# Table entries in groups of four, and score banks handed over singly, in a two-layer graph network on one core

## The chip, the core and the metric

The kernel runs on one core of one Trainium2 chip. The metric is the device time of one launch in microseconds (us). Five engines work side by side, each with its own stream of instructions: TensorE (PE in the profile, its weight loads PEld), VectorE (DVE), ScalarE (ACT), GpSimd (POOL) and SyncE (SP), which issues most transfers. They meet at semaphores: an instruction waits until a counter has a value, another one raises it when it is done.

## The reference

Two layers over 6250 nodes with 128 features and 100,000 edges, sorted by destination. The first layer weighs each edge by a score and averages over the edges of a source node; the second adds up relational messages. Cut to what matters here:

```python
h = maximum(layernorm(x), 0)
# first layer: 100 edge types, src and dst per edge
theta = maximum(emb[type] @ w1 + b1, 0) @ w2 + b2
score = (h@W)[src] @ a1 + (h[src]*cos(theta) + c_r) @ W_r @ a2 + (h@W)[dst] @ a3
e     = exp(-leaky_relu(score, 0.2))
local = segment_sum(e * (h@W)[dst], src) / segment_sum(e, src)
x = x + elu(local)
# second layer: 8 edge types
h = maximum(layernorm(x), 0)
x = x + segment_sum(relu(einsum(h, weight)[type8, src] + bias), dst)
```

The part of the score that belongs to the source node is a row of 100 numbers per node, one per edge type. It is precomputed into `table`; an edge picks its row by node and then its column by type.

## The kernel before, in words

Nodes lie in 49 windows of 128. The work on the first layer has three steps, and they overlap.

*Records.* Edges come sorted by destination. For chunks of 128 edges TensorE picks the rows of `table` by a one-hot matrix (`turn_marks`, `pick_rows`), ScalarE copies them out, and GpSimd scatters them, 128 rows by an indirect transfer, into `rows_d`, sorted by source window (L721). The edges are split into two parts of 55,000 and 45,000.

*Weighing.* Rows of `rows_d` are read back in blocks of 256 edges that belong to one source window each; `GB` = 3 blocks make a group, `CB` = 6 columns of 128 edges. Part 0 has 88 groups, part 1 has 75. Each of a turn's `KT` = 8 groups goes through a chain over all engines: SyncE loads its rows (`load_rows`), ScalarE subtracts the window's start (`relative`), VectorE (part 0) or GpSimd (part 1) makes the one-hot matrices (`one_hot`, L1092 and L734), TensorE transposes them (`turn_one_hot`, L1601), ScalarE copies them (`copy_one_hot`, L1353), TensorE gets the scores of all 100 types into banks 5 and 6 (`src_scores`, 18 products of 100 columns), VectorE picks the column of each edge's type (`score`: six picks at L1102, then `sc_b` and `lr_b`), ScalarE takes the exponential (`weight`, L1369), VectorE caps it (`cap`, L1115), ScalarE weighs the one-hot matrices with it (`weigh`, L1361), TensorE sums the weighted rows into bank 7 (`weighted_sums`), and VectorE adds the sums to the window's accumulator (`add_sums`, L1125).

The order on each engine is written out by `steps_of`, in which each call has a distance in groups: at step k VectorE adds group k-3, makes the one-hot of k+2 (part 0 alone), caps k-1 and scores k; TensorE transposes k+1, scores k and sums k-2; ScalarE weighs k-1. In part 0 every second step also carries a group of records of the other part (`mark_records` on VectorE, `pick_rows` on TensorE, L721 on GpSimd). Most steps stand in hardware loops of one turn.

*Which window?* A block's window and its first row are known only at run time. `make_table` (VectorE, L938) works them out into `wcol` and `ocol`, SyncE writes them to memory and loads them back as `tab_i["s"]` (row 0 first edges, row 1 windows) and `tab_w["s"]`. `entries` (L409 to L414) reads `count` of them into registers of one engine at L411, once a group on SyncE (L594), TensorE (L1607) and VectorE (L1120). The same helper reads 8 entries of `tab_i["d"]` for a group of records, and 4 entries of a third table, which lies in `table`, in the last stage of the kernel (L646, L1221).

Two semaphores govern banks 5 and 6: `b_got`, raised by the last product of a group, lets VectorE start on it; `b_lr`, raised by VectorE's last instruction of a group, lets TensorE write the next one.

Of the kernel before, what the change touches and what calls it, by code (L numbers as in the profile page):

```python
# [7 lines left out]
ENG = mybir.EngineType  # L8
# [4 lines left out]
ds = bass.ds  # L13

P = 128
N, D = 6250, 128
NW = -(-N // P)
LASTN = N - (NW - 1) * P
E = 100000
# [38 lines left out]
QB, GB, HB, HO, KT = 2, 3, 8, 4, 8  # L58
LOAD, NEAR, MARK, TURN, CAP, SUM, ADD = 5, 3, 2, 1, -1, -2, -3
CB = QB * GB  # L60
TAIL = P * QB
ROWS = (0, EDGES[0] + TAIL)
BLOCKS = tuple(-(-n // TAIL) + NW for n in EDGES)
GROUPS = (BOTH * KT, -(-BLOCKS[1] // GB))
ENTRY = (0, GROUPS[0] * GB)
assert GROUPS[0] * GB >= BLOCKS[0]
TURNS_B, REST_B = GROUPS[1] // KT, GROUPS[1] % KT
assert BOTH >= 3 and TURNS_B >= 3 and KT == 2 * HA == HB and 0 < REST_B <= KT + ADD and REST_B <= LOAD
assert FIRST * LEN[0] >= (2 * HA * GA + 1) * P and FROM[1] >= (4 * HA * GA + 1) * P

KD = -(-CHUNKS_D // P)
KS = tuple(-(-n * GB // P) for n in GROUPS)
ENTRIES_S = ENTRY[1] + P * KS[1]
GC, HC = 4, 4
WIDE = 2 * P
NWC = -(-N // WIDE)
# [14 lines left out]
def build(nc, x, src, dst, t100, t8, emb, w1, b1, w2, b2, c_r, W, W_r, a, w8, bias, out):  # L91
    with ExitStack() as ctx:
# [3 lines left out]
        def sem(name):  # L96
            return ctx.enter_context(nc.semaphore(name))
# [281 lines left out]
        p_one = sem("p_one")  # L379
        b_turned = sem("b_turned")  # L380
        b_oneT = sem("b_oneT")
        b_got = sem("b_got")
        b_lr = sem("b_lr")
        b_wg = sem("b_wg")
        b_cap = sem("b_cap")
# [103 lines left out]
        def _(sp):  # L489
# [87 lines left out]
            sp.dma_start(record_rows(1), rec_y[:, :, :].rearrange("p c f -> p (c f)")).then_inc(recs_out, 16)  # L577
            table_to_dram(2)
            sp.wait_ge(table_out, 96)
            load_table(2, tab_i["s"][:, ENTRY[1]:ENTRIES_S], tab_w["s"][:, ENTRY[1]:ENTRIES_S], P * KS[1])  # L580
            table_to_dram(3)
            sp.wait_ge(table_out, 128)
            sp.wait_ge(tables, 96)
# [7 lines left out]

            def load_rows(i, k):
                since(sp, b_sum, (i * KT + k) + 1 - HB)
                o = entries(ENG.SP, "s", 0, (i * KT + k) * GB, GB, E + PARTS * TAIL - TAIL)  # L594
                for b in range(GB):
                    sp.dma_start(rows_b[:, k, b, :, :], rows_d[ds(o[b], TAIL), :].rearrange(
                        "(p q) f -> p q f", q=QB)).then_inc(b_rows[k], 16)
# [61 lines left out]
        def _(pool):  # L659
# [6 lines left out]
                           allow_small_or_imprecise_dtypes=True).then_inc(iotas, 1)  # L666
            for t in range(PARTS):
                at = KD + sum(KS[:t])
                nc.gpsimd.iota(chunk_no[:, at:at + KS[t]], pattern=[[1, KS[t]]], base=0, channel_multiplier=KS[t],
                               allow_small_or_imprecise_dtypes=True).then_inc(iotas, 1)  # L670
            nc.gpsimd.memset(far[:, :], FAR)
            steps.link(nc.gpsimd.memset(farrec[:, :], FAR))
# [108 lines left out]
        def _(dve):  # L781
# [314 lines left out]
            def score(i, k):  # L1096

                p, g = k % 2, i * KT + k
                dve.wait_ge(b_got, g + 1)
                since(dve, b_wg, g - 1)  # L1100
                for c in range(CB):
                    last = v.scalar_tensor_tensor(junk_b[:, c, :], iota_c[:, 0:R], rows_b[:, k, c // QB, c % QB, C_TYPE:ROW],  # L1102
                                                  bank[5 + c // GB][:, (c % GB) * R:(c % GB + 1) * R],
                                                  ALU.is_equal, ALU.mult, accum_out=sel_b[:, p, c:c + 1])
                link(last)
                link(v.scalar_tensor_tensor(sc_b[:, p, :], sel_b[:, p, :], c_all[:, 0:1],  # L1106
                                            rows_b[:, k, :, :, C_A3].rearrange("p b q -> p (b q)"), ALU.add, ALU.add))
                v.scalar_tensor_tensor(lr_b[:, p, :], sc_b[:, p, :], 0.2, sc_b[:, p, :], ALU.mult, ALU.max).then_inc(b_lr, 1)  # L1108
# [8 lines left out]
            def add_sums(i, k):  # L1117

                g = i * KT + k
                w = entries(ENG.DVE, "s", 1, g * GB, GB, NW - 1)  # L1120
                dve.wait_ge(b_sum, g + 1)
                since(dve, b_added, g)
                for b in range(GB):
                    here = acc[:, ds(w[b], 1), :].rearrange("p o c -> p (o c)")
                    add = v.tensor_tensor(here, here, bank[7][:, b * ACC:(b + 1) * ACC], ALU.add)  # L1125
                    if b < GB - 1:
                        link(add)
                    else:
                        add.then_inc(b_added, 1)

            def steps_of(i, phase, ks=range(KT)):

                begin, end = ENTRY[phase] // GB, ENTRY[phase] // GB + GROUPS[phase]
                records = phase == 0 and not (isinstance(i, int) and not 0 <= i < BOTH - 1)
                steps.turn(i, 4 * KT + (3 * HA if records else 0), begin // KT + 1)
                for k in ks:
                    for d, make in ((ADD, add_sums), (MARK, one_hot), (CAP, cap), (0, score)):
                        to, slot = i + (k + d) // KT, (k + d) % KT
                        if (make is not one_hot or phase == 0) and (not isinstance(i, int) or begin <= to * KT + slot < end):
                            make(to, slot)  # L1140
                    if records and k % 2 == 0:
                        mark_records(ALONE + 1 + i, k // 2)
# [100 lines left out]
        def _(act):  # L1243
# [86 lines left out]
            def relative(i, k, phase):  # L1330

                p, g = k % 2, i * KT + k
                act.wait_ge(b_rows[k], 16 * GB * (i + 1))
                if isinstance(i, int) and i < BOTH:
                    since(act, b_one, g - 1)
                elif isinstance(i, int):
                    act.wait_ge(b_one, GROUPS[0])
                    since(act, p_one, g - 1 - GROUPS[0])
                elif phase == 0:
                    act.wait_ge(b_one, g - 1)  # L1340
                else:
                    act.wait_ge(p_one, g - 1 - GROUPS[0])
                for b in range(GB):
                    last = s.activation(rel_b[:, p, b, :], rows_b[:, k, b, :, C_SRC], ACT.Identity,  # L1344
                                        bias=tab_w["s"][:, ds(g * GB + b, 1)])
                last.then_inc(b_rel, 1)

            def copy_one_hot(i, k):

                g = i * KT + k  # L1350
                act.wait_ge(b_turned, g + 1)
                since(act, b_got, g - 1)
                s.copy(oneT_b[:, k % 2, :, :].rearrange("p j e -> p (j e)"), bank[4][:, :].bitcast(BF16)[:, 0:CB * P]).then_inc(b_oneT, 1)  # L1353

            def weigh(i, k):
# [14 lines left out]

            def steps_of(i, phase, ks=range(KT)):

                begin, end = ENTRY[phase] // GB, ENTRY[phase] // GB + GROUPS[phase]

                def valid(d, k):
                    return not isinstance(i, int) or begin <= i * KT + k + d < end
# [66 lines left out]
        def _(pe):  # L1443
# [160 lines left out]
            def src_scores(i, k):  # L1604

                g = i * KT + k
                w = entries(ENG.PE, "s", 1, g * GB, GB, NW - 1)  # L1607
                pe.wait_ge(b_oneT, g + 1)
                since(pe, b_lr, g)
                for c in range(CB):  # L1610
                    to = bank[5 + c // GB][:, (c % GB) * R:(c % GB + 1) * R]
                    for k2 in range(3):
                        last = mm(to, oneT_b[:, k % 2, c, :],
                                  table[:, ds(w[c // QB], 1), k2, T_S:TC].rearrange("p o c -> p (o c)"), k2 == 0, k2 == 2)
                last.then_inc(b_got, 1)

            def weighted_sums(i, k):

# [8 lines left out]

            def steps_of(i, phase, ks=range(KT)):

                begin, end = ENTRY[phase] // GB, ENTRY[phase] // GB + GROUPS[phase]  # L1630

                def valid(d, k):
                    return not isinstance(i, int) or begin <= i * KT + k + d < end
# [90 lines left out]
```

## Time and profile before

| what | us |
|---|---|
| median of 3 runs | 2870.18 (2867.28 to 2870.99) |
| profiled execution | 2872.3 |
| its span | 2870.5 |
| TensorE busy in it | 1755.5 (61%) |
| VectorE busy | 1591.8 (55%) |
| ScalarE busy | 908.3 (32%) |
| GpSimd busy | 1962.8 (68%) |

No engine is busy all the time, and the shares are means over stages. Sorting and the records of part 0 take the first 800 us, the weighing of both parts the next 890, the second layer the rest. Instructions that only set registers, wait or branch are left out of the busy time; where an engine stands still for one, the profile calls the idle time "issue".

### The profile page before, as it was taken

The page shows a single profiled execution, that of the slowest core. Times are in us where ns is not written, and L with a number is a line of the kernel's source. Part 1 is how long each engine was busy: PE and PEld are TensorE (multiplying, and loading weights), DVE is VectorE, ACT ScalarE, POOL GpSimd, SP SyncE. Part 2 cuts the span into 40 slices and gives each one's busy share as a digit, 9 for nine tenths or more (in the row PEclk, how much of TensorE's full clock was granted, in tenths as well). Part 3 has the DMA queues.
Part 4 walks back from the last instruction along what each step waited for, and adds up shares of the span by engine and source line. Part 5 has one row for each costly group of instructions (what it writes and reads, how often), then busy time and mean ns, then how long its engine had stood idle before and what let it go on. Part 6 is the DMA issues. An engine that isn't in the chain of part 4 may idle for free.

```text
span 2870.5 us, 60041 instructions
## 1 busy us (share of the span) xinstructions
PE 1755.5 (61%) x13156; PEld 1472.5 (51%) x13157; DVE 1591.8 (55%) x6202; ACT 908.3 (32%) x2495; POOL 1962.8 (68%) x2216
## 2 busy tenths in 40 slices
PE   2764544443468878787788839556565555555554
PEld 1542333333357767776666634355455555555554
DVE  6755211111157777776666677565655565556654
ACT  1621322222256666666777757200000000000000
POOL 0676677777777666665888860377777777777774
PEclk8866755565588999899999979777777777777776
DMA  3022222222244444443333325422222222222225
GB/s 82 24 50 63 47 53 54 53 52 52 52 130 110 106 106 105 110 109 85 81 96 95 93 68 240 151 55 54 55 54 55 54 55 54 55 55 54 55 54 78
DMA packets 388248, 219.26 MB, mean 76 GB/s; under 512 B 275425, under 2 KB 354181, under 8 KB 388005
## 3 DMA queue, kind: packets, MB, share of 16 engines
q1 hardware_dynamic: 335650, 112.14, 17.2%
q0 software_dynamic: 52480, 105.88, 13.4%
q14 instruction: 85, 0.70, 0.1%
q8 instruction: 33, 0.54, 0.1%
HBM read 133.75 MB, written 87.42 MB: 77 GB/s over the span
## 4 chain that ended last, share of the span: by engine, by line
PE 29%; issue 24%; DVE 21%; POOL 15%; DVEq 5%; SPq 2%; DMA 2%; ACT 1%; POOLq 0%; ACTq 0%
PE bank L1447 28%; POOL rows_d L721 14%; DVE onehots L1102 6%; DVE xs L1225 4%; DVEq L411 3%; DVE area L1125 3%; DVE onehots L1217 2%; DVE sc_b L1106 1%; DVEq L1125 1%; PE bank L1601 1%; SPq L503 1%; DVE work L999 1%; DVE cap_b L1115 1%; DVE work L1043 1%; DVEq L1225 0%
## 5 line engine op out<-in xcount | busy, mean ns | idle before, releaser
L721 POOL DMA_INDIRECT rows_d<-area,idx_a x832 | 860.1, 1034 | 343.5 <-issue 310.6
L772 POOL DMA_INDIRECT area<-msg_d,rec_c x808 | 763.2, 945 | 356.1 <-issue 351.2
L1447 PE MATMUL bank<-area,onehots 128*128 128x128 f32 x3232 | 580.8, 359 | 454.2 <-DVE onehots L1217 229.2
L1447 PEld LDWEIGHTS bank<-area,onehots 128*128 128x128 f32 x3232 | 552.3, 269 | 483.3 <-issue 479.2
L1447 PE MATMUL bank<-table,work 128*128 x5430 | 555.4, 240 | 98.5 <-DVE lr_b L1108 53.2
L1447 PEld LDWEIGHTS bank<-table,work 128*128 128x128 bf16 x5430 | 433.8, 103 | 221.7 <-issue 137.0
L1225 DVE TENSOR_TENSOR xs<-xs,bank 128x256 f32 x808 | 338.4, 419 | 229.2 <-PE bank L1447 116.4
L1361 ACT ACTIVATE onehots<-work,cap_b 128x128 f32<-128x128 bf16 x978 | 303.5, 390 | 163.3 <-DVE cap_b L1115 161.3
L1447 PE MATMUL bank<-xs,onehots 128*128 128x130 f32 x1956 | 287.7, 303 | 70.9 <-DVE area L1125 68.5
L1217 DVE TENSOR_SCALAR onehots<-table,rel_c 128x256 f32<-128x256 f32 x808 | 249.0, 369 | 145.8 <-PE bank L1447 135.5
L734 POOL TENSOR_SCALAR work<-iota_cb,rel_b 128x128 bf16<-128x128 bf16 x450 | 261.5, 600 | 78.1 <-issue 36.2
L1447 PEld LDWEIGHTS bank<-xs,onehots 128*128 128x128 f32 x1956 | 260.2, 211 | 88.4 <-issue 50.6
L1542 PE MATMUL bank<-identb,work 128*128 128x128 bf16 x832 | 87.1, 268 | 345.9 <-DVE work L1043 343.6
L1125 DVE TENSOR_TENSOR area<-area,bank 128x130 f32 x489 | 142.3, 291 | 230.2 <-issue 163.9
L1049 DVE COPY area<-rec_a 128x16 f32<-128x16 f32 x104 | 21.0, 202 | 445.6 <-DMA rows_d<-area,idx_a 442.9
L1102 DVE SCALAR_TENSOR_TENSOR onehots<-iota_c,xs,bank 128x100 bf16<-128x100 f32 x978 | 246.4, 315 | 11.7 <-PE bank L1447 11.3
L1542 PEld LDWEIGHTS bank<-identb,work 128*128 128x128 bf16 x832 | 68.2, 121 | 357.3 <-DVE work L1043 282.2
L1297 ACT COPY work<-bank 128x1024 bf16<-128x1024 bf16 x104 | 105.4, 1014 | 425.9 <-PE bank L1542 419.1
L1306 ACT COPY area<-bank 128x387 f32<-128x387 f32 (+1 forms) x312 | 129.0, 441 | 85.7 <-PE bank L1447 72.5
L1353 ACT COPY work<-bank 128x768 bf16<-128x768 bf16 x163 | 129.1, 792 | 82.2 <-PE bank L1601 80.2
L1043 DVE TENSOR_TENSOR work<-iota_cb,rel_a 128x1024 bf16<-128x1024 bf16 x104 | 127.4, 1225 | 5.6
L1344 ACT ACTIVATE rel_b<-xs,tab_w_s 128x2 f32<-128x2 f32 x489 | 109.7, 293 | 18.1 <-DMA xs<-rows_d 18.1
(213 smaller groups left out, 1428.5 us busy)
## 6 DMA issues: line engine op xcount, KB each, us to landing
xs<-rows_d SPq DMA_DIRECT2D x489, 132.0 KB
msg_d<-area SPq DMA_DIRECT2D x49, 512.0 KB, 2.6
rec_a<-rec_d SPq DMA_DIRECT2D x832, 2.5 KB
rows_d<-area,idx_a POOLq DMA_INDIRECT x832
rec_c<-rec_d SPq DMA_DIRECT2D x808, 2.5 KB
area<-msg_d,rec_c POOLq DMA_INDIRECT x808
out_x<-xs SPq DMA_DIRECT2D x1, 3072.0 KB
xs<-in_x SPq DMA_DIRECT2D x6, 448.0 KB, 6.3
```

What stands on the lines that cost most here:

```text
L721: nc.gpsimd.indirect_dma_start(out=rows_d[0:E + TAIL, :], out_offset=bass.IndirectOffsetOnAxis(ap=idx_a[:, j, c:c + 1], axis=0), in_=rows_ ...
L734: last = nc.gpsimd.tensor_scalar(one_b[:, k % HO, c, :], iota_cb[:, :], rel_b[:, k % 2, c // QB, c % QB:c % QB + 1], None, ALU.is_equal)
L772: nc.gpsimd.indirect_dma_start(out=msg_c[:, g, j, :], out_offset=None, in_=msg_d[:, :], in_offset=bass.IndirectOffsetOnAxis(ap=rec_c[:, g, ...
L1043: v.tensor_tensor(one_a[:, p, :, :], iota_cb[:, :].unsqueeze(1).to_broadcast([P, GA, P]), rel_a[:, p, :].unsqueeze(2).to_broadcast([P, GA, ...
L1102: last = v.scalar_tensor_tensor(junk_b[:, c, :], iota_c[:, 0:R], rows_b[:, k, c // QB, c % QB, C_TYPE:ROW], bank[5 + c // GB][:, (c % GB) ...
L1125: add = v.tensor_tensor(here, here, bank[7][:, b * ACC:(b + 1) * ACC], ALU.add)
L1217: last = v.tensor_scalar(one_c[:, g % (HC // 2), j, :], wide[:, :], rel_c[:, g, j:j + 1], None, ALU.is_equal)
L1225: link(v.tensor_tensor(here, here, bank[2 * g + j // 2][:, j % 2 * WIDE:(j % 2 + 1) * WIDE], ALU.add))
L1353: s.copy(oneT_b[:, k % 2, :, :].rearrange("p j e -> p (j e)"), bank[4][:, :].bitcast(BF16)[:, 0:CB * P]).then_inc(b_oneT, 1)
L1361: last = s.activation(onew_b[:, p, c, :], one_b[:, k % HO, c, :], ACT.Copy, scale=cap_b[:, p, c:c + 1])
L1447: return t_.matmul(o, l, r, start=start, stop=stop)
L1542: last = t_.transpose(bank[0][:, :].bitcast(BF16)[:, c * P:(c + 1) * P], one_a[:, j % 2, c, :], identb[:, :])
```

## The change

Each group of three blocks gets four entries in the table instead of three (`GS` = 4; the fourth is the first block of the next group and is not used). Every engine reads all four at once. The tables get longer: one partition of `make_table` now works out one group, so both tables have four columns instead of three and two.

Besides, `b_got` becomes two semaphores, one for each bank: VectorE starts its three picks of bank 5 when that bank is full, and waits for bank 6 ahead of its fourth. A new semaphore `b_picked`, raised by VectorE's third pick, lets TensorE write bank 5 for the next group; only bank 6 waits for `b_lr`.

```diff
+GS = 4
-ENTRY = (0, GROUPS[0] * GB)
+ENTRY = (0, GROUPS[0] * GS)
-KS = tuple(-(-n * GB // P) for n in GROUPS)
-ENTRIES_S = ENTRY[1] + P * KS[1]
+KS = (GS, GS)
+ENTRIES_S = ENTRY[1] + GROUPS[1] * GS
...
-                o = entries(ENG.SP, "s", 0, (i * KT + k) * GB, GB, E + PARTS * TAIL - TAIL)
+                o = entries(ENG.SP, "s", 0, (i * KT + k) * GS, GS, E + PARTS * TAIL - TAIL)
...
-                nc.gpsimd.iota(chunk_no[:, at:at + KS[t]], pattern=[[1, KS[t]]], base=0, channel_multiplier=KS[t],
+                nc.gpsimd.iota(chunk_no[:, at:at + GS], pattern=[[1, GS]], base=0, channel_multiplier=GB,
...
-                dve.wait_ge(b_got, g + 1)
                 since(dve, b_wg, g - 1)
                 for c in range(CB):
+                    if c % GB == 0:
+                        dve.wait_ge(b_got[c // GB], g + 1)
                     last = v.scalar_tensor_tensor(junk_b[:, c, :], iota_c[:, 0:R], rows_b[:, k, c // QB, c % QB, C_TYPE:ROW],
...
+                    if c == GB - 1:
+                        last.then_inc(b_picked, 1)
...
-                w = entries(ENG.DVE, "s", 1, g * GB, GB, NW - 1)
+                w = entries(ENG.DVE, "s", 1, g * GS, GS, NW - 1)
...
-                since(act, b_got, g - 1)
+                since(act, b_got[1], g - 1)
...
-                w = entries(ENG.PE, "s", 1, g * GB, GB, NW - 1)
+                w = entries(ENG.PE, "s", 1, g * GS, GS, NW - 1)
                 pe.wait_ge(b_oneT, g + 1)
-                since(pe, b_lr, g)
                 for c in range(CB):
+                    if c % GB == 0:
+                        since(pe, b_picked if c == 0 else b_lr, g)
...
-                last.then_inc(b_got, 1)
+                    if c % GB == GB - 1:
+                        last.then_inc(b_got[c // GB], 1)
```

On TensorE, in the loop of part 1, this stands between the transposes of one group and the first scores of another; `tab_i_s` is the table, ISA rows compute addresses. Before:

```order
L1601 MATMUL bank<-identb,work 128x128 x5
L411 ISA
L411 TENSOR_LOAD tab_i_s
L1447 ISA [waits b_lr,b_oneT]
L1447 MATMUL bank<-table,work 128x100
```

Now:

```order
L1607 MATMUL bank<-identb,work 128x128 x5
L414 ISA
L414 TENSOR_LOAD tab_i_s
L1453 ISA [waits b_picked,b_oneT]
L1453 MATMUL bank<-table,work 128x100
```

The load stands where it stood, and the wait behind it is for the third pick instead of for `lr_b`. A little further on the same engine, where the scores pass from bank 5 to bank 6, before:

```order
L1447 ISA
L1447 MATMUL bank<-table,work 128x100
L1447 ISA
L1447 MATMUL bank<-table,work 128x100
L1447 ISA
L1447 MATMUL bank<-table,work 128x100 x4
```

Now:

```order
L1453 ISA
L1453 MATMUL bank<-table,work 128x100
L1453 ISA
L1453 MATMUL bank<-table,work 128x100
L1453 ISA
L1453 MATMUL bank<-table,work 128x100
L1453 MATMUL bank<-table,work 128x100 [waits b_lr]
L1453 MATMUL bank<-table,work 128x100 x2
```

The tenth product of the eighteen has the wait for `lr_b` now; the products themselves stand as before. On VectorE, in the same loop, from the cap of one group to the load for the next additions (`onehots` and `sel_b` are what a pick writes), before:

```order
L1115 TENSOR_SCALAR cap_b<-wg_b 128x6 [waits b_onew,b_wg]
L1099 REGISTER_ALU
L1102 SCALAR_TENSOR_TENSOR onehots,sel_b<-iota_c,xs,bank 128x100 [waits b_wg,b_got]
L1102 SCALAR_TENSOR_TENSOR onehots,sel_b<-iota_c,xs,bank 128x100 x5
L463 REGISTER_ALU
L1106 SCALAR_TENSOR_TENSOR sc_b<-sel_b,c_all,xs 128x6 [waits vstep]
```

Now:

```order
L1121 TENSOR_SCALAR cap_b<-wg_b 128x6 [waits b_onew,b_wg]
L1105 REGISTER_ALU [waits b_wg]
L1106 SCALAR_TENSOR_TENSOR onehots,sel_b<-iota_c,xs,bank 128x100 [waits b_got0]
L1106 SCALAR_TENSOR_TENSOR onehots,sel_b<-iota_c,xs,bank 128x100 x2
L1106 SCALAR_TENSOR_TENSOR onehots,sel_b<-iota_c,xs,bank 128x100 [waits b_got1]
L1106 SCALAR_TENSOR_TENSOR onehots,sel_b<-iota_c,xs,bank 128x100 x2
L466 REGISTER_ALU
L1112 SCALAR_TENSOR_TENSOR sc_b<-sel_b,c_all,xs 128x6 [waits vstep]
```

One wait has come into the middle of the six picks, and the wait for `b_wg` has moved from the pick to the register instruction ahead of it. No row has changed its place.

## Rows read from the trace of the kernel before

**Rows 1.** Source view of L411: engine, operation, tile, count: duration ns min/median/max, starts.

```profile
L411 SPq TENSOR_LOAD <-table x202: 297/301/495, 1826.6 to 2822.9; - x101
L411 DVEq TENSOR_LOAD <-table x202: 339/343/361, 1842.1 to 2850.3; - x101
L411 SPq TENSOR_LOAD <-tab_i_s x163: 664/672/870, 800.7 to 1656.5; - x163
L411 PEldq TENSOR_LOAD <-tab_i_s x163: 763/776/918, 809.0 to 1675.9; - x163
L411 DVEq TENSOR_LOAD <-tab_i_s x163: 739/746/860, 825.2 to 1686.5; - x163
L411 PEldq TENSOR_LOAD <-tab_i_d x104: 587/593/727, 139.3 to 1313.6; - x104
```

**Rows 2.** Waits, 915 to 1310 us: who, releaser, us in total, times, longest.

```profile
DVE area L1125 <- issue: 72.8, 57, 4.2
...
DVE area L1125 <- PE bank L1447: 4.6, 5, 0.9
```

**Rows 3.** Timeline of VectorE, first stretch: start us, us, operation, [idle before].

```profile
1110.73 0.29 DVE L1125 TENSOR_TENSOR area<-area,bank 128x130 f32 x1 [4.11 <-issue]
...
1161.84 0.29 DVE L1125 TENSOR_TENSOR area<-area,bank 128x130 f32 x1 [4.07 <-issue]
```

**Rows 4.** Timeline of VectorE, second stretch: first additions of groups 68 apart.

```profile
1383.30 0.29 DVE L1125 TENSOR_TENSOR area<-area,bank 128x130 f32 x1 [0.81 <-issue]
...
1674.50 0.29 DVE L1125 TENSOR_TENSOR area<-area,bank 128x130 f32 x1 [0.82 <-issue]
```

**Rows 5.** Timeline of VectorE, one group of the second stretch.

```profile
1400.92 1.16 DVE L1125 TENSOR_TENSOR area<-area,bank 128x130 f32 x3 [1.01 <-issue]
...
1402.07 0.32 DVE L1102 SCALAR_TENSOR_TENSOR onehots<-iota_c,xs,bank 128x100 bf16<-128x100 f32 x1
...
1404.98 1.16 DVE L1125 TENSOR_TENSOR area<-area,bank 128x130 f32 x3 [0.92 <-issue]
```

**Rows 6.** Timeline of all engines, one period of the second stretch.

```profile
1408.71 3.48 POOL L734 TENSOR_SCALAR work<-iota_cb,rel_b 128x128 bf16<-128x128 bf16 x6 [0.96 <-issue]
...
1412.32 0.51 PE L1601 MATMUL bank<-identb,work 128*128 128x128 bf16 x6
...
1413.53 1.49 PE L1447 MATMUL bank<-table,work 128*128 x18 [0.70 <-issue]
...
1413.64 1.16 DVE L1125 TENSOR_TENSOR area<-area,bank 128x130 f32 x3 [0.92 <-issue]
...
1415.05 0.32 DVE L1102 SCALAR_TENSOR_TENSOR onehots<-iota_c,xs,bank 128x100 bf16<-128x100 f32 x1
1415.06 1.86 ACT L1361 ACTIVATE onehots<-work,cap_b 128x128 f32<-128x128 bf16 x6 [0.83 <-DVE cap_b L1115]
...
1417.12 0.60 POOL L734 TENSOR_SCALAR work<-iota_cb,rel_b 128x128 bf16<-128x128 bf16 x1 [0.72 <-issue]
```

**Rows 7.** Timeline of TensorE, two groups of the first stretch, and a sum before.

```profile
1131.21 2.52 PE L1447 MATMUL bank<-xs,onehots 128*128 128x130 f32 x12
...
1141.53 1.43 PE L1447 MATMUL bank<-table,work 128*128 x18 [0.70 <-issue]
...
1147.86 1.58 PE L1447 MATMUL bank<-xs,onehots 128*128 128x130 f32 x12 [0.57 <-DVE area L1125]
1149.28 2.78 PE L1447 MATMUL bank<-table,work 128*128 x24
...
1153.30 0.22 PE L1447 MATMUL bank<-table,work 128*128 x1 [0.74 <-issue]
```

**Rows 8.** Groups of GpSimd, 300 to 790 us: count, busy us, mean ns, idle.

```profile
L721 POOL DMA_INDIRECT rows_d<-area,idx_a x378 | 374.9, 992 | 115.2 <-issue 115.2
```

**Rows 9.** Timeline of VectorE in `make_table` for part 0: one column.

```profile
159.24 0.27 DVE L950 TENSOR_SCALAR_CACHE_REDUCE junkw<-cumblk,chunk_no 128x49 f32<-128x49 f32 x1
...
159.86 0.27 DVE L950 TENSOR_SCALAR_CACHE_REDUCE junkw<-cumblk,chunk_no 128x49 f32<-128x49 f32 x1
```

More of the change, by code:

```diff
@@ L71 @@
 KD = -(-CHUNKS_D // P)
-KS = tuple(-(-n * GB // P) for n in GROUPS)
-ENTRIES_S = ENTRY[1] + P * KS[1]
+KS = (GS, GS)
+ENTRIES_S = ENTRY[1] + GROUPS[1] * GS
+assert max(GROUPS) <= P and GB < GS
 GC, HC = 4, 4
@@ L381, in build @@
         b_oneT = sem("b_oneT")
-        b_got = sem("b_got")
+        b_got = [sem(f"b_got{b}") for b in range(2)]
+        b_picked = sem("b_picked")
         b_lr = sem("b_lr")
@@ L579, in _ @@
             sp.wait_ge(table_out, 96)
-            load_table(2, tab_i["s"][:, ENTRY[1]:ENTRIES_S], tab_w["s"][:, ENTRY[1]:ENTRIES_S], P * KS[1])
+            load_table(2, tab_i["s"][:, ENTRY[1]:ENTRIES_S], tab_w["s"][:, ENTRY[1]:ENTRIES_S], GROUPS[1] * GS)
             table_to_dram(3)
@@ L1131, in steps_of @@
             def steps_of(i, phase, ks=range(KT)):
-                begin, end = ENTRY[phase] // GB, ENTRY[phase] // GB + GROUPS[phase]
+                begin, end = ENTRY[phase] // GS, ENTRY[phase] // GS + GROUPS[phase]
                 records = phase == 0 and not (isinstance(i, int) and not 0 <= i < BOTH - 1)
@@ L1344, in relative @@
                     last = s.activation(rel_b[:, p, b, :], rows_b[:, k, b, :, C_SRC], ACT.Identity,
-                                        bias=tab_w["s"][:, ds(g * GB + b, 1)])
+                                        bias=tab_w["s"][:, ds(g * GS + b, 1)])
                 last.then_inc(b_rel, 1)
@@ L1371, in steps_of @@
             def steps_of(i, phase, ks=range(KT)):
-                begin, end = ENTRY[phase] // GB, ENTRY[phase] // GB + GROUPS[phase]
+                begin, end = ENTRY[phase] // GS, ENTRY[phase] // GS + GROUPS[phase]
                 def valid(d, k):
@@ L1628, in steps_of @@
             def steps_of(i, phase, ks=range(KT)):
-                begin, end = ENTRY[phase] // GB, ENTRY[phase] // GB + GROUPS[phase]
+                begin, end = ENTRY[phase] // GS, ENTRY[phase] // GS + GROUPS[phase]
                 def valid(d, k):
```

## The prediction, made before the changed kernel ran

> **What bounds the kernel now.** The change touches only the two stretches that weigh the edges of the first layer, 88 groups in the first and 75 in the second. I read, in this order: the register loads of the helper `entries` (L411), the table of waits of the first stretch, VectorE's order of time there, TensorE's, then all engines in one period of the second stretch.
>
> The loads come first because no busy time holds them: they are sequencer work, and show only as idle time "issue" of their engine. A load of 3 entries of `tab_i_s` takes 746 ns on VectorE, 776 on TensorE's queue, 672 on SyncE. The stage at the end loads 4 entries at once, each set starting at a multiple of 4 entries, in 343 ns on VectorE and 301 on SyncE; 8 entries of `tab_i_d` take TensorE 593 [rows 1]. Fewer entries cost more here: a count of 4 or 8 is cheaper than 3.
>
> First stretch: VectorE's one idle time that counts is "issue" ahead of its additions (72.8 us in 395), nearly all of it this load; it waits 4.6 us for TensorE [rows 2]. So VectorE is the bound. One turn of eight groups takes 1161.84 - 1110.73 = 51.11 us, which includes one stop of some 4 us at the loop's end [rows 3].
>
> Second stretch: GpSimd makes the one-hot matrices here, and 68 groups take 1674.50 - 1383.30, 4.28 us each [rows 4]. Inside a turn of the loop the period is 4.24, and three cycles lie close together. VectorE alone: 1404.98 - 1400.92 = 4.06, with no wait but its load [rows 5]. TensorE alone: transposes to scores 1.21 with the load between (1412.32 to 1413.53), scores 1.49 [rows 6], sums 1.42 (1147.86 to 1149.28, where nothing held what came next [rows 7]): 4.12. The third runs through four engines: GpSimd's one-hot 3.48, to the transposes 0.13, one period, 1.21 to the scores, 1.52 until VectorE picks (1415.05), 2.91 until its next additions (1402.07 to 1404.98), 1.42 to ScalarE's weighing (1413.64 to 1415.06), that 1.86, and 0.20 to GpSimd's next start [rows 5, 6]. The sum is 12.73 us and one period. GpSimd has four slots, so this is worth four periods: 12.73 / 3 = 4.24, just what is seen. That cycle binds; TensorE and VectorE are 0.1 and 0.2 behind it.
>
> **The change part by part.**
>
> *The load of 4 entries.* The same instruction with another count, and a start at a multiple of 16 bytes. VectorE: I take 343 ns, 403 less; the row is the same engine with the same count. TensorE has no row of 4: from above the 593 of 8 entries, from below half of that, 297; SyncE's ratio 301/672 on 776 gives 348, and I take 345, 0.43 less. Nothing hides VectorE's load in the first stretch, so all of it is saved, unless another engine takes over: 88 x 0.403 = 35.5 us, a turn of 47.9. Who is next? TensorE's pair of groups runs from 1141.53 to 1153.30, 11.77; without its wait of 0.57 for VectorE and with two shorter loads it needs 10.34 or so. Three of eight sums run at half the rate, 2.52 against 1.58 [rows 7], and a turn is then 4 x 10.34 + 3 x 0.94 = 44.2. GpSimd's scatter takes 490 / 378 = 1.30 us a piece where it never waits [rows 8], 32 of them 41.5 us. Both stay under 47.9, but a pair with a slow sum (11.3) is over VectorE's 11.77 - 0.81 = 10.96. If TensorE cannot catch up, two such pairs a turn cost 0.35 each, 11 turns 8 us. The term is 27 to 35.5; I take all.
>
> By the Trainium skill, Runtime: NRT & Kernel Launch, section Instruction fetch mechanics, such a load costs about 200 ns per register, in bulk too; 4 entries would then be dearer than 3. The trace has 593 ns for eight, 74 a register, against it; what the rule would make of the time is the third rival.
>
> *The two banks one by one.* TensorE may write bank 5 for the next group after VectorE's third pick instead of after `lr_b`; VectorE may start after 9 of 18 matrix products. In the first stretch VectorE never waits for them: nothing there. In the second it takes up to half of TensorE's 1.49, 0.7, out of the four-engine cycle. Nothing of the order on either engine moves; VectorE has one wait more in the middle of its picks and one less outside. If that wait broke the overlap of two picks, it would cost what a dependent addition waits at most: three take 1.16 [rows 6], one 0.29 [rows 3], so (1.16 - 0.87) / 2 = 0.14; and nothing at least, as a pick with two met waits starts where the additions end, 1400.92 + 1.16 to 1402.07 [rows 5]. I take nothing, the nearer row; 0.14 would cost 163 x 0.14 = 23 us in full.
>
> Second stretch, the new periods: VectorE 4.06 - 0.40 = 3.66; TensorE 4.12 - 0.43 = 3.69; the cycle (12.73 - 0.40 - 0.43 - 0.70) / 3 = 3.73, or 3.97 with nothing from the banks. Three cycles within 0.07 of each other don't run undisturbed: I take 3.77, and 0.04 for the loop's end, as now: 3.81. So 75 x (4.28 - 3.81) = 35 us; bounds 75 x 0.59 = 44 (3.69) and 75 x 0.27 = 20 (4.01).
>
> *The tables.* Each further column of a table costs two linked reductions, 159.86 - 159.24 = 0.62 us [rows 9]. The first table gets one; VectorE then waits for a scatter anyway. The second gets two, 1.24, ahead of the scatter's restart. I count 1.2; from below zero, if the transfers behind it are late anyway; from above 1.9. The transfers of the tables grow by some kilobytes ahead of long waits: nothing. ScalarE's bias columns and SyncE's loads only move in the table; SyncE saves 0.37 a group and is not waited for.
>
> **Sum.** The profiled execution took 2872.3 us, 1.8 around its span, 2.1 over the median of the runs. 2872.3 - 35.5 - 35 + 1.2 = 2803.0; by the median 2801.
>
> **Rivals.**
> 1. *Another cycle takes over*, TensorE at half rate in the first stretch (27) and the four-engine cycle without help of the banks in the second (20): 2870 - 47 + 1 = 2824. For it: the cycles lie within 0.3 us of each other. Against: TensorE's 44.2 against 47.9 a turn. It lies in my range; beyond it only if TensorE's load stays near 593 as well, about 2835.
> 2. *The load doesn't get shorter*, because 746 ns is the price of a sequencer's read in these crowded stretches and 343 that of a calm one. Only the banks remain: the cycle 12.03 / 3 = 4.01, under VectorE's 4.06 and TensorE's 4.12; 4.28 to 4.16 gives 75 x 0.12 = 9 us, 2862. Against: TensorE loads 8 entries in 593 in the very same stretch.
> 3. *Slower: the price is by the register.* 746 / 3 = 249 each; the fourth adds 249 ns on VectorE, 88 x 0.249 = 22 us in the first stretch, as nothing covers it. In the second TensorE would need 4.12 + 0.26 = 4.38 where the cycle has 4.24 now: 75 x 0.14 = 10 us. 2870 + 22 + 10 + 1 = 2903. It decides from the point where a load of 4 takes over 746. For it: only the row of 3. Against: both rows of 4, the row of 8.
> 4. *More than forecast*: 3.66 a group and the loop's end hidden, 46 us: 2870 - 35.5 - 46 = 2788 or a few below.
>
> **How the numbers follow.** Forecast 0.74, rival 1 outside my range 0.10, rival 2 0.06, rival 3 0.04, more than forecast 0.06. Range: the terms' bounds, 2870 - 35.5 - 44 = 2790 and 2870 - 27 - 20 + 2 = 2825; some of the wait's 23 us, where VectorE binds, and the fourth rival's edge make it 2788 to 2830. Less than 0.2%, 5.7 us, can't be told from no change. Forecast, rivals 1, 2 and 4 are faster by more than that, but rival 2 only where the banks give two thirds of the 9 us: faster 0.94, same 0.02, slower 0.04.
>
> **What would show it.** Loads of `tab_i_s` at 343 ns on VectorE and 300 to 400 on TensorE's queue, else rivals 2 or 3. Idle time ahead of the additions 0.5 us instead of 0.9. A turn of the first stretch at 47.9; 49 or more with VectorE's additions released by TensorE means rival 1. Second stretch at 3.8 a group; at 4.0, with GpSimd still idle 0.5 us or more between one-hots, the banks gave nothing. VectorE's first pick starting before TensorE's eighteenth product ends shows that they did. I am wrong if the loads shorten and a turn stays at 51.

## The result, and the profile after

The changed kernel takes 2800.95 us (median of 4 runs, 2799.45 to 2811.35) against 2870.59 of the kernel before; the ratio of the runs is 0.977, with a 95% interval of 0.974 to 0.979. Timed once more beside the experiments it took 2805.07 (0.979, 0.977 to 0.981). The forecast was 2801, so the sum came out. Its terms did not all: below, two of them are smaller than forecast, and one resource that was waved through, GpSimd, now holds VectorE up.

The register loads after the change, by engine (duration in ns: least, median, largest), to be set beside [rows 1]:

```profile
L414 SPq TENSOR_LOAD <-tab_i_s x163: 297/301/504, 798.0 to 1597.6; - x163
L414 PEldq TENSOR_LOAD <-tab_i_s x163: 330/334/402, 806.1 to 1614.6; - x163
L414 DVEq TENSOR_LOAD <-tab_i_s x163: 339/344/523, 821.5 to 1624.4; - x163
```

746 became 344 on VectorE, 776 became 334 on TensorE, 672 became 301 on SyncE: the forecast's 343, 345 and 301.

First stretch, VectorE's additions of groups 22 and 70, six turns apart, which answer to [rows 3]:

```profile
952.59 0.29 DVE L1131 TENSOR_TENSOR area<-area,bank 128x130 f32 x1 [0.40 <-issue]
...
1245.23 0.29 DVE L1131 TENSOR_TENSOR area<-area,bank 128x130 f32 x1 [0.40 <-issue]
```

A turn is (1245.23 - 952.59) / 6 = 48.77 us, and 48.49 in the second profile; 51.11 before, 47.9 forecast. The tables of waits of this stretch (engine, line, what it waited for, total us, times, longest) show why. Of the table of before [rows 2], GpSimd's row:

```profile
POOL rows_d L721 <- issue: 132.3, 248, 4.1
```

And after the change:

```profile
POOL rows_d L724 <- issue: 72.9, 239, 0.3
...
DVE area L1131 <- issue: 56.6, 62, 4.0
...
DVE area L1052 <- DMA rows_d<-area,idx_a: 5.5, 8, 1.1
```

Look at the largest single wait, not at the sum. GpSimd now has 239 pauses ahead of its scatters and none is longer than 0.3 us, the step from one scatter to the next: it never stands idle. VectorE has a new row: some 0.7 us in nearly every turn it waits for a scatter to have left (L1052). That is nearly all that parts the turn from the 47.9 of VectorE alone: GpSimd has become a bound beside it.

Second stretch, groups 90 and 158, which answer to [rows 4]:

```profile
1352.45 0.29 DVE L1131 TENSOR_TENSOR area<-area,bank 128x130 f32 x1 [0.28 <-issue]
...
1612.97 0.29 DVE L1131 TENSOR_TENSOR area<-area,bank 128x130 f32 x1 [0.42 <-issue]
```

260.52 / 68 = 3.83 us a group, 3.81 forecast. That the banks pass one by one is seen in one group of TensorE and VectorE:

```profile
1437.66 1.44 PE L1453 MATMUL bank<-table,work 128*128 x18 [0.25 <-issue]
...
1438.62 0.32 DVE L1106 SCALAR_TENSOR_TENSOR onehots<-iota_c,xs,bank 128x100 bf16<-128x100 f32 x1
...
1439.10 0.32 DVE L1106 SCALAR_TENSOR_TENSOR onehots<-iota_c,xs,bank 128x100 bf16<-128x100 f32 x1
...
1439.34 0.31 DVE L1106 SCALAR_TENSOR_TENSOR onehots<-iota_c,xs,bank 128x100 bf16<-128x100 f32 x1
```

The first pick starts at 1438.62, while the eighteen products run until 1437.66 + 1.44 = 1439.10. From the third pick to the fourth, across the new wait, it is 0.24 us as between any two: the wait costs nothing.

### The profile page after: what moved, and what is told of

Same layout as the page of the kernel before. It is cut to its first block, busy times and chain, and to the rows that moved or that the text cites. A ratio compares the mean times of both kernels' runs of the same rounds, so it can differ in the third digit from the quotient of the medians.

```text
span 2809.5 us, 59979 instructions
## 1 busy us (share of the span) xinstructions
PE 1717.9 (61%) x13156; PEld 1434.4 (51%) x13157; DVE 1589.5 (57%) x6214; ACT 908.7 (32%) x2495; POOL 2011.8 (72%) x2216
## 4 chain that ended last, share of the span: by engine, by line
PE 25%; issue 24%; DVE 22%; POOL 17%; DVEq 4%; DMA 3%; SPq 2%; ACT 2%; POOLq 0%; ACTq 0%
PE bank L1453 24%; POOL rows_d L724 16%; DVE onehots L1106 6%; DVE xs L1231 4%; DVE area L1131 3%; DVE onehots L1223 3%; DVEq L414 2%; DMA rows_d<-area,idx_a 1%; DVE sc_b L1112 1%; POOL work L737 1%; ACT onehots L1367 1%; DVE cap_b L1121 1%; DVEq L1131 1%; SPq L506 1%; DVEq L1231 1%
## 5 line engine op out<-in xcount | busy, mean ns | idle before, releaser
L724 POOL DMA_INDIRECT rows_d<-area,idx_a x832 | 908.6, 1092 | 280.1 <-issue 249.6
L1453 PE MATMUL bank<-area,onehots 128*128 128x128 f32 x3232 | 575.0, 356 | 460.3 <-DVE onehots L1223 229.1
L1453 PEld LDWEIGHTS bank<-area,onehots 128*128 128x128 f32 x3232 | 546.0, 265 | 490.0 <-issue 485.7
L1453 PE MATMUL bank<-table,work 128*128 x5430 | 543.2, 235 | 31.2 <-issue 28.2
L1453 PEld LDWEIGHTS bank<-table,work 128*128 128x128 bf16 x5430 | 420.0, 100 | 152.2 <-issue 63.2
L1453 PE MATMUL bank<-xs,onehots 128*128 128x130 f32 x1956 | 271.1, 291 | 93.4 <-DVE area L1131 92.7
L1453 PEld LDWEIGHTS bank<-xs,onehots 128*128 128x128 f32 x1956 | 243.6, 200 | 106.7 <-issue 70.4
L1052 DVE COPY area<-rec_a 128x16 f32<-128x16 f32 x104 | 21.0, 202 | 449.4 <-DMA rows_d<-area,idx_a 447.1
```

The lines of the kernel that those rows point to most:

```text
L724: nc.gpsimd.indirect_dma_start(out=rows_d[0:E + TAIL, :], out_offset=bass.IndirectOffsetOnAxis(ap=idx_a[:, j, c:c + 1], axis=0), in_=rows_ ...
L1453: return t_.matmul(o, l, r, start=start, stop=stop)
```

## The experiments

*turn* is one of eight groups in the first stretch (groups 22 to 70, divided by 6), *period* one group in the second (90 to 158, divided by 68), both from the profiled execution. Ratios are against the kernel before on the same chip.

| kernel | median us | ratio (95%) | turn | period |
|---|---|---|---|---|
| before | 2865 to 2871 | | 51.18 | 4.28 |
| changed kernel | 2800.95 | 0.977 (0.974 to 0.979) | 48.77 | 3.83 |
| after_again | 2805.07 | 0.979 (0.977 to 0.981) | 48.49 | 3.83 |
| loads_only | 2815.36 | 0.982 (0.979 to 0.984) | 48.63 | 3.96 |
| banks_only | 2866.00 | 0.999 (0.998 to 1.000) | 51.12 | 4.26 |
| count4 | 2889.98 | 1.008 (1.006 to 1.010) | 52.10 | 4.45 |
| dve3 | 2859.97 | 0.998 (0.997 to 0.999) | 51.11 | 4.27 |
| pe3 | 2806.03 | 0.979 (0.977 to 0.981) | 47.88 | 3.96 |
| no_load | 2757.17 | 0.962 (0.960 to 0.963) | 44.56 | 3.81 |
| by_column | 2804.11 | 0.977 (0.975 to 0.979) | 49.58 | 3.82 |
| early4 | 2768.92 | 0.967 (0.965 to 0.968) | 45.84 | 3.79 |
| early3 | 2809.64 | 0.981 (0.979 to 0.983) | 47.73 | 4.09 |
| unrolled | 2779.20 | 0.970 (0.968 to 0.972) | 46.58 | 3.75 |
| early_unrolled | 2772.16 | 0.968 (0.966 to 0.970) | 45.73 | 3.74 |

### The same kernel again

> The changed kernel once more. Its profiled execution took 2811 us where its three other runs took 2799 to 2801, so this run says which of the two its profile shows here. If the 10 us belong to that one execution, the new profile has a span near 2799, a first stretch with a turn of eight groups at 48.7 us or below, and a second stretch at 3.83 us a group. If they belong to profiling as such, the span is again near 2809.

The span is 2803.0 and the other runs 2804.75 to 2810.47: the 2811 belonged to one execution, and not to profiling, as an execution without a profile took 2810 here. The turn is 0.3 us shorter, the period the same. Runs of one kernel spread by up to 12 us, so a difference below that is read from the stretch concerned, not from the total.

### The two parts alone

Loads only takes the new table and loads and leaves the semaphores:

```diff
-        b_got = [sem(f"b_got{b}") for b in range(2)]
-        b_picked = sem("b_picked")
+        b_got = sem("b_got")
...
+                since(pe, b_lr, g)
                 for c in range(CB):
-                    if c % GB == 0:
-                        since(pe, b_picked if c == 0 else b_lr, g)
```

> Four entries a group as in the changed kernel, the old two semaphores for the banks. Theory: the loads alone make the first stretch, so a turn of eight groups is the same as in the changed kernel (48.7 us), and GpSimd's scatters follow one another without a pause there. In the second stretch the four-engine cycle keeps the whole of TensorE's scores: (12.73 - 0.83) / 3 = 3.97, with the loop's end 4.01 a group where the changed kernel has 3.83; 75 x 0.18 = 13 us slower than the changed kernel, about 2814. Rival: the banks bring nothing once both loads are short; 3.83 a group and 2801.

2815, 48.63 and 3.96, near the theory's 2814, 48.7 and 4.01; the changed kernel is 10 us faster in the same series, for 13 forecast. Banks only is the reverse edit, on the kernel before.

> Three entries a group as before, the two banks handed over one by one. Theory: the first stretch stays at 51.1 us a turn; in the second VectorE's 4.06 and TensorE's 4.12 bind in place of the cycle, 4.16 a group with the loop's end, 75 x 0.12 = 9 us under the kernel before: 2861. Rival: the banks carry the gain of the second stretch, about 3.85 a group and 2838.

2866: 2.8 us under the 2868.8 of its own series, by an interval that reaches 1.000. The period fell by 0.03 where the theory took 0.12 off. So the parts don't add: the banks bring 0.03 a group alone and 0.12 behind the loads (3.96 to 3.83). What stands in their way alone is VectorE, here in one group:

```profile
1434.26 0.29 DVE L1129 TENSOR_TENSOR area<-area,bank 128x130 f32 x1 [0.94 <-issue]
...
1438.48 0.29 DVE L1129 TENSOR_TENSOR area<-area,bank 128x130 f32 x1 [0.92 <-issue]
```

4.22 from addition to addition, and the profile lists no wait between but that for its load (0.92 to 0.94). The run dve3 below bears it out: with the banks as here and TensorE's load short, VectorE's long load alone keeps the period at 4.27.

### Is it the count or the start?

One number in three loads of the kernel before:

```diff
-                w = entries(ENG.DVE, "s", 1, g * GB, GB, NW - 1)
+                w = entries(ENG.DVE, "s", 1, g * GB, GB + 1, NW - 1)
```

> The kernel before with one number changed in its three loads: each reads 4 entries instead of 3, still from starts 3 entries apart, so that only every fourth start lies on 16 bytes; tables and banks as before. Theory: the count alone decides. Loads of about 343 ns on VectorE, 334 on TensorE, 301 on SyncE whatever the start, and the time of the kernel with only the loads changed, near 2814. Rival: the start on 16 bytes is needed. Three loads of four then stay near 746 ns, a quarter of the gain is left, about 2856.

The theory fell, and the rival with it, which had no price above 746. The loads, and two groups of VectorE beside each other in the second stretch:

```profile
L411 SPq TENSOR_LOAD <-tab_i_s x163: 302/868/1050, 795.8 to 1671.6; - x163
L411 PEldq TENSOR_LOAD <-tab_i_s x163: 333/1001/1166, 804.0 to 1691.9; - x163
L411 DVEq TENSOR_LOAD <-tab_i_s x163: 346/965/1179, 820.0 to 1702.6; - x163
```

```profile
1392.55 1.16 DVE L1125 TENSOR_TENSOR area<-area,bank 128x130 f32 x3 [1.04 <-issue]
...
1396.09 0.29 DVE L1125 TENSOR_TENSOR area<-area,bank 128x130 f32 x1 [0.42 <-issue]
```

Group 92 starts at entry 276, a multiple of 4: idle 0.42. Group 91, at 273, has 1.04. It is so throughout: every fourth load is short, the others take 965 ns, more than three entries did, and the kernel is slower than before. The next run asks the converse, a start on 16 bytes with three entries, on VectorE alone:

```diff
-                w = entries(ENG.DVE, "s", 1, g * GS, GS, NW - 1)
+                w = entries(ENG.DVE, "s", 1, g * GS, GB, NW - 1)
```

> The changed kernel, but VectorE reads 3 entries again, now from starts 4 entries apart. Theory: a load goes entry by entry unless it takes four from a start on 16 bytes; VectorE's load is back at about 750 ns, VectorE binds the first stretch at 51.1 us a turn (11 x 2.5 = 27 us) and the second at 4.10 a group (75 x 0.27 = 20 us): about 2850 beside 2803 of the changed kernel. Rival: the start on 16 bytes alone makes a load short; 343 ns and 2803.

```profile
L414 PEldq TENSOR_LOAD <-tab_i_s x163: 330/335/504, 803.6 to 1665.4; - x163
L414 DVEq TENSOR_LOAD <-tab_i_s x163: 742/747/877, 818.9 to 1677.6; - x163
```

747 ns; turn and period are back at those of before, and the total is 6 us under the 2865.94 of its series. The price was right, the theory's 4.10 and 2850 were too low. So it takes both. The prices fit a simple count: four entries from a start on 16 bytes go in one read, anything else is paid entry by entry. VectorE: 344 for one read, 747 for three, 965 for four, 202 and 207 for each further one. TensorE: 334, 776, 1001, so 221 and 222; its eight entries in 593 [rows 1] fit two reads of four.

By the Trainium skill, Runtime: NRT & Kernel Launch, section Instruction fetch mechanics, a load into registers costs about 200 ns a register, in bulk too. These runs agree for each further entry where a load isn't made of fours on 16 bytes (202 to 222), and differ where it is (344 for VectorE's four, 593 for TensorE's eight).

### Whose load matters?

TensorE reads three again, VectorE and SyncE four:

> The changed kernel, but TensorE reads 3 entries again (775 ns). Theory: in the first stretch GpSimd's scatters bind, and TensorE has room, 44.2 + 8 x 0.43 = 47.6 us a turn against 48.6, so the turn stays at 48.6; the second stretch goes back to TensorE's 4.12 to 4.20 a group, 75 x 0.35 = 26 us: about 2829. Rival: TensorE with its slow sums is what holds the first stretch at 48.6 us; then the turn grows by one or two us for each slow pair, over 50, and the time is over 2845.

2806: no slower than the changed kernel, and the mechanism was over-priced. The second stretch lost 0.13 a group (some 10 us), not 0.35; the first gained 0.6 to 0.9 us a turn, which nobody expected. Its 47.88 is the forecast's 47.9 for VectorE alone: VectorE's table of waits has no row for a scatter there. TensorE's order of time in the second stretch shows where 0.35 shrank:

```profile
1483.48 0.50 PE L1607 MATMUL bank<-identb,work 128*128 128x128 bf16 x6
1484.57 1.41 PE L1453 MATMUL bank<-table,work 128*128 x18 [0.59 <-issue]
1485.94 1.58 PE L1453 MATMUL bank<-xs,onehots 128*128 128x130 f32 x12
1487.82 0.51 PE L1607 MATMUL bank<-identb,work 128*128 128x128 bf16 x6 [0.31 <-POOL work L737]
```

With the long load, transposes to scores takes 1.09 here, scores 1.37, sums 1.57 (the next transposes stand ready at 1487.51): 4.03, and it then waits 0.31 for GpSimd; other steps are shorter, 3.96 in the mean. With dve3 beside it: VectorE's load carries nearly the whole change, and TensorE's next to nothing in the total. SyncE's was not tried alone.

### What bounds the first stretch now?

VectorE's load is left out there, and its sums go to three fixed windows instead:

```diff
-                w = entries(ENG.DVE, "s", 1, g * GS, GS, NW - 1)
+                w = entries(ENG.DVE, "s", 1, g * GS, GS, NW - 1) if phase else None
...
-                    here = acc[:, ds(w[b], 1), :].rearrange("p o c -> p (o c)")
+                    here = acc[:, ds(w[b], 1) if phase else slice(b, b + 1), :].rearrange("p o c -> p (o c)")
```

> The changed kernel without VectorE's load in the first stretch: its sums go to three fixed windows, so the accumulator of the first part is wrong; everything else is as it was. Theory: GpSimd binds the first stretch, 32 scatters of 1.22 us and 0.30 between them, 48.6 us a turn, and the turn stays there. Rival: VectorE still binds; without 0.4 us in each of eight groups the turn falls to about 45.4, and the time by 11 x 3.2 = 35 us to 2768.

2757 and a turn of 44.56: the rival's way, and further than its 2768 and 45.4. My theory fell in this form, and so would a plain "VectorE binds", since GpSimd is idle in neither kernel. GpSimd's scatters as a group (count, busy us, mean ns, idle ahead), the kernel before, the changed one, the one without the load:

```profile
L721 POOL DMA_INDIRECT rows_d<-area,idx_a x224 | 239.0, 1067 | 120.5 <-issue 120.5
```

```profile
L724 POOL DMA_INDIRECT rows_d<-area,idx_a x225 | 273.9, 1217 | 68.6 <-issue 66.2 <-DVE idx_a L1053 2.4
```

```profile
L724 POOL DMA_INDIRECT rows_d<-area,idx_a x224 | 243.0, 1085 | 68.3 <-issue 68.3
```

The idle time of the last two is 0.30 a scatter, all of it the step between two. 32 x (1.217 + 0.305) = 48.7 and 32 x (1.085 + 0.305) = 44.5: GpSimd's time is the turn in both, but one scatter has no fixed price.

The edit also took out more than eight loads. Two rows of this run's table of waits:

```profile
DVE area L1052 <- DMA rows_d<-area,idx_a: 33.9, 24, 2.7
DVE area L1131 <- issue: 2.5, 6, 0.4
```

The changed kernel stands still for 3.6 to 4.0 us ahead of one addition in each turn; here no such idle time is longer than 0.4. VectorE's jump back to the start of its loop, which stands there, takes 0.2 us in place of 2.8 to 3.1, and the loop has 278 rows of the trace a turn in place of 319; that its length decides was not tried. So VectorE now waits 33.9 us in some seven turns for scatters, and the 4.2 us of this run are not the price of its loads alone.

GpSimd and VectorE in the changed kernel show what changes the price of a scatter:

```profile
1076.55 0.97 POOL L724 DMA_INDIRECT rows_d<-area,idx_a  x1 [0.30 <-issue]
1077.82 1.68 POOL L724 DMA_INDIRECT rows_d<-area,idx_a  x1 [0.30 <-issue]
1079.81 0.97 POOL L724 DMA_INDIRECT rows_d<-area,idx_a  x1 [0.30 <-issue]
1081.09 1.79 POOL L724 DMA_INDIRECT rows_d<-area,idx_a  x1 [0.30 <-issue]
```

```profile
1077.70 0.96 DVE L1095 TENSOR_TENSOR work<-iota_cb,rel_b 128x768 bf16<-128x768 bf16 x1
...
1080.80 1.23 DVE L1046 TENSOR_TENSOR work<-iota_cb,rel_a 128x1024 bf16<-128x1024 bf16 x1
```

The scatter of 1077.82 starts 0.12 into VectorE's one-hot and ends 0.84 after that ends (1078.66 to 1079.50); the one of 1081.09 ends 0.85 after the other wide operation (1082.03 to 1082.88). The two others take 0.97. From 840 to 1240 us, 98 of 264 scatters start under one of these two operations, and each ends 0.84 or 0.85 after it; the other 166 take 0.97 to 0.99, also where such an operation begins while they run. In the kernel before, GpSimd paused now and then, and 48 of 256 start so. A scatter that starts under such an operation is held until it is over. To test that the operation is the cause, VectorE makes the matrices by columns, in operations with one matrix and one number per row:

```diff
-                v.tensor_tensor(one_b[:, k % HO, :, :], iota_cb[:, :].unsqueeze(1).to_broadcast([P, CB, P]),
-                                rel_b[:, k % 2, :, :].rearrange("p b q -> p (b q)").unsqueeze(2).to_broadcast([P, CB, P]),
-                                ALU.is_equal).then_inc(b_one, 1)
+                for c in range(CB):
+                    last = v.tensor_scalar(one_b[:, k % HO, c, :], iota_cb[:, :], rel_b[:, k % 2, c // QB, c % QB:c % QB + 1],
+                                           None, ALU.is_equal)
+                last.then_inc(b_one, 1)
```

> The changed kernel, but VectorE makes the one-hot matrices of the first stretch and of the records column by column, six and eight operations that read one matrix and one number per row, in place of one operation that reads two operands of full width. Theory: GpSimd's scatter is held up while VectorE runs the wide two-operand operation (0.95 and 1.22 us); without it no scatter takes over 1.1 us, their mean falls from 1.22 to about 0.98, and GpSimd needs 32 x 1.28 = 41 us a turn. Then VectorE binds again: with equal cost of the one-hots 47.1 to 47.9 us a turn, 8 to 16 us under the changed kernel; if each column costs 0.24 us, as the picks do, the turn gets 6 us longer instead. Rival: the scatters are slow in this stretch for the memory's sake (transfers of 110 GB/s against 54 ahead of it); then their mean stays at 1.22.

```profile
L724 POOL DMA_INDIRECT rows_d<-area,idx_a x214 | 208.0, 972 | 121.4 <-issue 121.4
```

No scatter is held (0.97, the longest 1.01) and GpSimd is idle again, with transfers as dense as before (110 GB/s against 113): shown, the hold is VectorE's wide two-operand operation. Its width and its second operand went together, so which of the two it takes is not shown. The time did not fall, as the columns cost VectorE 0.1 more for six and 0.2 more for eight, and VectorE took over at 49.6 a turn.

By the Trainium skill, SBUF — State Buffer, section "SBUF: two separate sides", VectorE and GpSimd share a pair of memory ports as an exclusive lock: a VectorE operation with two inputs from SBUF, against a GpSimd operation that reads SBUF, keeps the other out for the whole instruction if it starts first. The rows agree for an operation of VectorE that starts first (ends 0.84 and 0.85 behind, none held by columns). The 34 that began while a scatter ran took the same 0.95 and 1.23 as the others.

### Does the load have to be paid at all?

VectorE's load for the next group is issued a step ahead: in the first stretch right behind the one-hot operation, in the second behind the sixth pick; the first group of a turn keeps its own. First on the changed kernel, then with three entries on the kernel before.

```diff
+            def windows_of(i, k):
+                return entries(ENG.DVE, "s", 1, (i * KT + k) * GS, GS, NW - 1)
...
+                        if place(k, MARK):
+                            one_hot(*place(k, MARK))
+                        load_next()
```

> The changed kernel with VectorE's load of four entries moved ahead, in seven of a turn's eight groups: in the first stretch it stands behind the one-hot operation of the step before (0.95 us), in the second behind the sixth pick of the step before. Theory: a load begins about 0.1 us after the instruction ahead of it began, so a long operation covers it; the idle time ahead of the additions falls from 0.45 to 0.1 in the first stretch, and VectorE gives GpSimd the turn of the run without a load, 44.4 us, some 45 with the one load left: 11 x 3.6 = 40 us. Second stretch: VectorE under 3.5, GpSimd's one-hots 3.48 and 0.14 bind, 3.7 a group, 75 x 0.13 = 10 us. About 2753. Rival: GpSimd holds the first stretch at 48.6 and the load is only moved; 2790 to 2803.

> The kernel before (three entries, banks as before) with VectorE's load moved ahead in the same way. Theory: where a load is covered its count costs nothing: 0.75 us lies under the one-hot of 0.95, the first stretch falls to some 45 us a turn as with four entries. In the second stretch a sixth pick of 0.3 covers a part alone, and TensorE's load stays: 4.15 a group. 2868 - 11 x 6 - 75 x 0.13 = 2792. Rival: the count costs its price wherever the load stands; 2850 and more.

One step of VectorE in early4 (the load is no row of it):

```profile
1081.33 0.95 DVE L1095 TENSOR_TENSOR work<-iota_cb,rel_b 128x768 bf16<-128x768 bf16 x1
1082.19 0.16 DVE L1123 TENSOR_SCALAR cap_b<-wg_b 128x6 f32<-128x6 f32 x1
...
1084.08 0.17 DVE L1116 SCALAR_TENSOR_TENSOR lr_b<-sc_b 128x6 f32<-128x6 f32 x1
1084.27 0.29 DVE L1136 TENSOR_TENSOR area<-area,bank 128x130 f32 x1
```

The additions start 0.02 after `lr_b` ends, and nothing is late behind the one-hot: the load is covered. 2769, 32 to 36 us under the changed kernel, and no run that does the whole work is faster. It missed its 2753 because the turn stopped at 45.8 and the period at 3.79. Early3 came to 2810 where 2792 was forecast: even three entries at 747 ns, covered, win 56 us without any new table. Its turn of 47.73 still holds one open load and the longer ones of TensorE; which of these keeps it from 45 was not tried.

The last two write out VectorE's loops, `for i in range(1, BOTH - 1): steps_of(i, 0)` in place of the hardware loop, and the same in the second stretch:

> The changed kernel with VectorE's two hardware loops of the weighing written out turn by turn (9 and 8 turns); the other engines keep theirs. Theory: VectorE's stop of 3.3 us ahead of the load once a turn is the loop's jump back; code in a row has none, and VectorE and GpSimd together set the turn: 48.6 - 3.3 = 45.3 us, and 0.6 us in each turn of the second stretch: 2803 - 36 - 5 = 2762. Rival: GpSimd's scatters set the turn by themselves; the stop is taken up elsewhere, the turn stays over 48 us, 2800.

> Both of these, on top of the changed kernel. Theory: VectorE is then far below GpSimd in the first stretch, and GpSimd's scatters alone set it: 32 x (0.97 + 0.30) = 41 us a turn and what is held up behind VectorE's wide operations, 42 to 44.4 as in the run without a load; the second stretch 3.65 a group: about 2740. Rival: each of the two hides the other's gain, and it is no faster than the better one of them.

2779, where 2762 was forecast: the stop at the turn's end is the loop's, and 1.9 to 2.2 of its 3.3 us come out. The rest moved: VectorE's waits in that kernel have

```profile
POOL rows_d L724 <- issue: 57.9, 190, 0.3
...
DVE area L1052 <- DMA rows_d<-area,idx_a: 22.1, 24, 2.0
```

Ahead of GpSimd's scatters nothing is longer than 0.3, and VectorE waits for them, 22 us in under six turns. Both edits together, 2772, are no faster than early4 (45.73 against 45.84 a turn): the rival's case. Whichever way VectorE is made faster, GpSimd and the hold it suffers stop the turn between 44.6 and 46.6. How many scatters start under a wide operation, and how early in it (mean 1.22 us a scatter in the changed kernel, 1.12 in early4, 1.08 without the load), follows from how the two engines fall against each other; what sets it was not settled.

## Why the prediction was right, and where it was not

*The price of the load*: right in size on all three engines. Its reason was half of it: "another count, and a start at a multiple of 16 bytes" went together in one clause, and "fewer entries cost more" was read from rows in which count and start differ at once. The third rival's price by the register was called contradicted by the row of eight; count4 and dve3 show that it holds for every load but fours on 16 bytes. It was right to keep it as a rival: with the table left as it was, its slower case happened (2890).

*First stretch, 35.5 us*: this step failed in one term. "GpSimd's scatter takes 1.30 us a piece where it never waits, 32 of them 41.5" was read from 300 to 790 us [rows 8], where the mean is 0.99 and 46 of 378 scatters are held. In the stretch itself one takes 1.21 to 1.22 and 0.30, together 1.52, so GpSimd needs 48.5 to 48.7, over VectorE's 47.9, which itself was right (pe3). A row of the kernel before already had a mean of 1.067 there. From first to last addition the stretch went from 531.5 to 501.4 and 502.3 us: 29 to 30, within the 27 to 35.5 given, but by another engine than the TensorE of the bound. (The sums that the bound calls "at half the rate" took 2.52 for 1.58, at a granted clock of 0.62 in the mean; the term used the measured 0.94.)

*Second stretch, 35 us*: 3.83 for 3.81, right. The ranking of its three cycles was not. "VectorE alone 4.06" was one of the short periods; with nothing but its load in the way it takes up to 4.22 (banks_only), and 4.27 in the mean with the turn's end (dve3), as much as the cycle of 4.24 and the 4.28, so it was already bound with it, and banks alone gave 2.8 us, not 9. "TensorE alone 4.12" added up phases from different groups; with its long load it runs at 3.96 (pe3). With the loads short and nothing from the banks, the four-engine cycle was to give 3.97, 4.01 with the loop's end; 3.96 was measured (loads_only), which fits, though no run shows that it is this cycle that binds there. From addition 88 to 162 the gain is 30 to 32 us.

*The tables, 1.2 us*: no run shows it. The first addition comes at 822.1 and 818.9 in the changed kernel, at 820.5, 820.6 and 813.3 in the three experiments with the old tables (banks_only, count4, early3), and at 826.1 in the profile of before: the spread hides it.

*The sum*: the two stretches gave 59 to 62 of the 70.5 they were to give. The profiles differ by 61 and 67.5 us; the medians by 69.6 and 63.7. A part of the difference (7 us of the 67.5) lies ahead of the first addition, where the change touches only the tables and the profile of before was late. The total is nearer to the forecast than its terms are, and that the first median fell on 2801 is in part luck: the second is 2805.

## What to carry to other kernels

Read small tables into registers four at a time from starts on 16 bytes, or put the load behind a long instruction of the same engine, where it costs nothing. Each alone was worth about the same here (53 us in loads_only, 56 in early3), the second needs no new table, and both together with the banks gave 96. When a bound goes, take the next engine's time from the stretch itself and beside the work that will then run next to it, never from a calmer stretch. And two changes that each free one of several nearly equal cycles don't add up: try them alone and together.

## What the runs showed of the hardware that was not expected

- One count more can make a load dearer or cheaper: 746 ns for three entries, 965 for four from other starts, 344 for four on 16 bytes (VectorE).
- A scatter that GpSimd starts under a wide two-operand operation of VectorE ends 0.84 us after that operation, whether this takes 0.95 or 1.23; else it takes 0.97.
- A hardware loop's jump back on VectorE took 2.7 to 3.2 us where the loop has 319 rows of the trace a turn or more, and 0.2 to 0.3 where it has 247 to 278.
- VectorE runs a register load beside the instruction ahead of it: an operation of 0.95 us covered loads of 344 ns and of 747 (the idle time ahead of the additions of the first stretch is 0.02 us in the median in both).
